# Attention output product as three fp32r products, with the orders of the engines laid out anew

**Profile.** One profiled execution on the slowest core, in us unless ns is written; L12 is line 12 of the kernel. 1 busy time (PEld: TensorE's weight loads), 2 busy tenths in 40 slices (PEclk: granted clock), 3 DMA queues, 4 the chain that ended last, 5 costly groups with the idle time before them and its releaser, 6 DMA issues.

```text
span 850.1 us, 11034 instructions
## 1 busy us (share of the span) xinstructions
PE 829.2 (98%) x3863; PEld 578.7 (68%) x3863; DVE 701.1 (82%) x1045; ACT 627.7 (74%) x819; POOL 19.9 (2%) x37
## 2 busy tenths in 40 slices
...
GB/s 244 93 1 49 1 1 2 0 50 51 0 1 49 2 0 50 15 35 14 7 0 1 1 149 0 40 11 2 0 38 79 2 34 1 1 1 2 1 32 69
DMA packets 10364, 23.98 MB, mean 28 GB/s; under 512 B 1182, under 2 KB 2120, under 8 KB 9544
## 3 DMA queue, kind: packets, MB, share of 16 engines
...
...
## 4 chain that ended last, share of the span: by engine, by line
PE 90%; DVE 5%; ACT 3%; issue 1%; ACTq 0%; DVEq 0%
PE bank L1257 19%; PE bank L1258 19%; PE bank L1259 18%; PE bank L1281 6%; PE bank L1388 4%; PE bank L1355 3%; PE bank L1285 3%; PE bank L1288 3%; PE bank L1364 2%; PE bank L1375 2%; PE bank L1326 1%; PE bank L1521 1%; PE bank L1439 1%; PE bank L1505 1%; PE bank L1403 1%; PE bank L1347 1%
## 5 line engine op out<-in xcount | busy, mean ns | idle before, releaser
L806 ACT ACT_TABLE_LOAD x88 | 112.9, 1283 | 1.6
L1257 PE MATMUL bank<-hl,W2h 128*128 128x512 f32 x256 | 110.5, 432 | 0.0
L1257 PE MATMUL bank<-x1l,W1h 128*128 128x512 f32 x256 | 109.9, 429 | 0.2
L655 ACT ACTIVATE HF<-bank,allvec 128x512 f32<-128x512 f32 x128 | 82.9, 686 | 36.5 <-PE bank L1259 33.1
L1258 PE MATMUL bank<-hh,W2l 128*128 128x512 f32 x256 | 100.5, 393 | 0.0
L1258 PE MATMUL bank<-x1h,W1l 128*128 128x512 f32 x256 | 100.4, 392 | 0.0
L1259 PE MATMUL bank<-x1h,W1h 128*128 128x512 f32 x256 | 100.3, 392 | 0.0
L1259 PE MATMUL bank<-hh,W2h 128*128 128x512 f32 x256 | 100.2, 392 | 0.0
L1257 PE MATMUL bank<-xl,WAh 128*128 128x512 f32 x192 | 82.1, 428 | 1.7 <-DVE xl L837 1.7
L947 DVE TENSOR_TENSOR hl<-HF,hh 128x1024 fp32r<-128x1024 f32 x64 | 80.3, 1255 | 2.2
L1258 PE MATMUL bank<-xh,WAl 128*128 128x512 f32 x192 | 76.1, 396 | 0.0
...
## 6 DMA issues: line engine op xcount, KB each, us to landing
...
```

The source lines that it names most:

```text
L655: act.activation(HF[:, j % 2, f % 2], slot(f"U{f}", L, t), ACT.Gelu_apprx_tanh, bias=col(L, "b1", f)).then_inc(S["h"], 1)
L806: act.preload_act_table_set(need)
L1257: pe.matmul(out, wh, l, start=start, stop=False)
```

**Starting point.**

| what | number |
|---|---|
| time, median of 3 | 851.78 us (850.87 to 852.17) |
| the profiled execution: time, span | 852.06 us, 850.1 us |
| TensorE (PE) matmuls busy | 829.2 us, 98% |
| VectorE (DVE) busy | 701.1 us, 82% |
| ScalarE (ACT) busy | 627.7 us, 74% |
| output product, lines of 128 fp32 records | 58.3 us |
| share of the chain that ended last on PE | 90% |
| granted TensorE clock, mean | 0.993 |

**Task.**

```python
for i in range(NUM_BLOCKS):
    residual = x
    q = x @ Wq[i] + bq[i]
    k = x @ Wk[i] + bk[i]
    v = x @ Wv[i] + bv[i]
    Q = jax.nn.elu(q) + 1.0
    K = jax.nn.elu(k) + 1.0
    KV = jnp.einsum('nsh,nsh->nh', K, v, precision='highest')
    Ksum = jnp.sum(K, axis=1)
    Z = 1.0 / (Q * Ksum[:, None, :] + 1e-06)
    V = Q * KV[:, None, :] * Z
    a = jax.nn.gelu(V @ Wo[i] + bo[i])
    a = jax.nn.gelu(a)
    x = _ln(a + residual, ln1_s[i], ln1_b[i])
    residual = x
    h = jax.nn.gelu(x @ W1[i] + b1[i])
    f = jax.nn.gelu(h @ W2[i] + b2[i])
    x = _ln(f + residual, ln2_s[i], ln2_b[i])
```

**Change tried.** The output product's two operands are split in high and low parts, as those of the other products are. `VH` lies over `Q`, `VL` over `V`, `WOh` over the place of `SS1`, `WOl` over `WO`. ScalarE gets steps `vh` (per tile) and `wo` (per layer), VectorE `vl` and `wo`. The sum of squares of the first norm is written over its own first half instead of into `SS1`, so the next tile's squares wait for the variance product of the tile before. `Q` of the next layer, and the load that lies over it, wait for the output product. All orders, the PSUM banks and the filler matmuls of the last stage are set anew.

```diff
 PE_ORDER = steps_of("""
-    K0:00 K1:00 K0:01 V0:00 Q0:00 Q1:00 V1:00 K1:01 Q0:01 Q1:01 V0:01 V1:01 Q0:02 K0:02 K1:02 V0:02 V1:02 Q1:02
-    K0:03 O0:00 O1:00 K1:03 O0:01 Q0:03 mean1:00 Q1:03 V0:03 V1:03 O1:01 var1:00 O0:02 O1:02 O0:03 O1:03
...
+    K0:00 K1:00 Q0:00 V0:00 Q1:00 V1:00 K0:01 K1:01 V0:01 Q0:01 Q1:01 V1:01 V0:02 K0:02 K1:02 K0:03 K1:03 Q0:02
+    Q1:02 Q0:03 V1:02 V0:03 O0:00 O1:00 V1:03 O0:01 Q1:03 O1:01 mean1:00 var1:00 O0:02 O1:02 O0:03 O1:03
...
 FILL = {(step, a, b): int(n) for w in """
-    pv:00*33 ao:00*29 ga:10*9 ms:11*24 f1:10*10 sct:10*15 var:02*23
+    pv:00*23 pv:01*19 ao:00*7 ga:10*9 tp:11*7 var:00*12 f1:10*6 sct:10*15 var:02*23
     """.split() for at, n in [w.split("*")] for step, a, b in steps_of(at)}
...
+    VH, VL = over("Q", 0, "VH", [P, KC, TOKENS], F32R), over("V", 0, "VL", [P, 2, KC, TW], F32R)
     for n in (1, 2):
         RS[n], SQ[n], SS[n] = sb(f"RS{n}", [P, TW]), sb(f"SQ{n}", [P, KC, TW]), sb(f"SS{n}", [P, TW])
         Y0[n], Y2[n] = sb(f"Y0{n}", [P, TW]), sb(f"Y2{n}", [P, TW])
+    WOh, WOl = over("SS1", 0, "WOh", [P, KC, D], F32R), over("WO", 0, "WOl", [P, KC, D], F32R)
...
+        if w == "o":
+            return [x[:, :, :].rearrange("p k n -> p (k n)") for x in (WO, WOh, WOl)]
...
-            after(sp, "vln", LAST - TILES + 1 + t)
+            after(sp, "o_mm", LAST - TILES + 1 + t)
             sp.dma_start(B[:, :, tile_slice(t)], x_0[:, :, tile_slice(t)]).then_inc(s_xo[t], 16)
...
+            if step == "vh":
+                after(act, "vdiv", u)
+                act.activation(VH[:, :, tile_slice(t)], V[:, t % 2], ACT.Copy).then_inc(S["vh"], 1)
...
-                after(act, f"ss{k}", u - 1)
+                after(act, "var_mm1" if k == 1 else "ss2", u - 1)
                 act.activation(SQ[k][:, :, :], R[k][:, t % 2], ACT.Square).then_inc(S[f"sq{k}"], 1)
...
                 if step == "q":
-                    after(dve, "vln", u - TILES)
+                    after(dve, "o_mm", u - TILES)
...
+            if step == "vl":
+                after(dve, "vh", u)
+                dve.tensor_tensor(VL[:, t % 2], V[:, t % 2], VH[:, :, tile_slice(t)].bitcast(F32),
+                                  ALU.subtract).then_inc(S["vl"], 1)
...
-                after(dve, f"var_mm{k}", u - 1)
-                dve.tensor_tensor(SS[k][:, :], SQ[k][:, 0], SQ[k][:, 1], ALU.add).then_inc(S[f"ss{k}"], 1)
+                if k == 2:
+                    after(dve, "var_mm2", u - 1)
+                dve.tensor_tensor(SQ[1][:, 0] if k == 1 else SS[2][:, :], SQ[k][:, 0], SQ[k][:, 1], ALU.add).then_inc(S[f"ss{k}"], 1)
...
             if step[0] == "O":
-                pe.wait_ge(s_stg["o"], 16 * (L + 1))
-                after(pe, "vdiv", u)
+                pe.wait_ge(s_wl["o"], L + 1)
+                after(pe, "vl", u)
                 for k in range(KC):
-                    mm = pe.matmul(out, WO[:, k, cols], V[:, t % 2, k], start=(k == 0), stop=(k == KC - 1))
+                    mm = three(out, WOh[:, k, cols], WOl[:, k, cols], VH[:, k, tile_slice(t)], VL[:, t % 2, k],
+                               k == 0, k == KC - 1)
                 mm.then_inc(S["o_mm"], 1)
...
-                pe.matmul(out, ones_inv[:, :], SS[n][:, :], start=True, stop=True).then_inc(S[f"var_mm{n}"], 1)
+                pe.matmul(out, ones_inv[:, :], SQ[1][:, 0] if n == 1 else SS[2][:, :], start=True,
+                          stop=True).then_inc(S[f"var_mm{n}"], 1)
```

More of the change, by code:

```diff
@@ L43 @@
 PE_ORDER = steps_of("""
-    K0:00 K1:00 K0:01 V0:00 Q0:00 Q1:00 V1:00 K1:01 Q0:01 Q1:01 V0:01 V1:01 Q0:02 K0:02 K1:02 V0:02 V1:02 Q1:02
-    K0:03 O0:00 O1:00 K1:03 O0:01 Q0:03 mean1:00 Q1:03 V0:03 V1:03 O1:01 var1:00 O0:02 O1:02 O0:03 O1:03
-    mean1:01 U0:00 U1:00 U2:00 var1:01 U3:00 U4:00 mean1:02 U5:00 U6:00 D0:00 U7:00 D1:00 var1:02 D2:00 mean1:03
-    U0:01 U1:01 D3:00 U2:01 U3:01 U4:01 mean2:00 D0:01 U5:01 U6:01 U7:01 D1:01 var1:03 D2:01 var2:00 U0:02 U1:02
-    U2:02 U3:02 D3:01 D0:02 U4:02 U5:02 mean2:01 U6:02 U7:02 D1:02 K0:10 K1:10 D2:02 var2:01 U0:03 Q0:10 Q1:10
@@ L49 @@
[L49 to L77, removed]
-    f.oh:00 c.o:31 f.ga:00 f.tx:10 f.tx:11 f.ms:00 c.var1:30 f.sc:10 f.qk:00 f.v:00 f.mask:00 f.sc:11 f.s:00
@@ new lines @@
+    Q1:02 Q0:03 V1:02 V0:03 O0:00 O1:00 V1:03 O0:01 Q1:03 O1:01 mean1:00 var1:00 O0:02 O1:02 O0:03 O1:03
+    mean1:01 U0:00 U1:00 U2:00 U3:00 U4:00 var1:01 U5:00 D0:00 U6:00 U7:00 D1:00 mean1:02 U0:01 U1:01 D2:00
+    var1:02 U2:01 U3:01 D3:00 D0:01 U4:01 U5:01 D1:01 mean2:00 U6:01 U7:01 D2:01 var2:00 mean1:03 U0:02 U1:02
+    U2:02 U3:02 U4:02 var1:03 U5:02 D3:01 D0:02 U6:02 D1:02 mean2:01 U7:02 K0:10 K1:10 D2:02 var2:01 D3:02 U0:03
+    V0:10 V1:10 Q0:10 mean2:02 Q1:10 K0:11 K1:11 V0:11 U1:03 V1:11 var2:02 U2:03 U3:03 Q0:11 Q1:11 D0:03 U4:03
@@ new lines @@
+    U5:03 U6:03 U7:03 O0:10 O1:10 D1:03 K0:12 K1:12 mean1:10 V0:12 V1:12 D2:03 var1:10 D3:03 Q0:12 O0:11 O1:11
+    Q1:12 mean2:03 U0:10 U1:10 U2:10 U3:10 U4:10 mean1:11 var2:03 U5:10 D0:10 U6:10 D1:10 U7:10 D2:10 var1:11
+    D3:10 K0:13 K1:13 V0:13 Q0:13 mean2:10 Q1:13 V1:13 U0:11 U1:11 U2:11 U3:11 U4:11 U5:11 U6:11 D0:11 U7:11
+    var2:10 D1:11 O0:12 O1:12 O0:13 O1:13 D2:11 mean1:12 D3:11 V0:20 var1:12 Q0:20 K0:20 mean2:11 V1:20 mean1:13
+    Q1:20 K1:20 U0:12 U1:12 U2:12 U3:12 U4:12 var1:13 U5:12 U6:12 D0:12 U7:12 D1:12 var2:11 D2:12 U0:13 U1:13
@@ new lines @@
+    D3:12 U2:13 U3:13 K0:21 K1:21 mean2:12 Q0:21 Q1:21 U4:13 V0:21 var2:12 V1:21 D0:13 U5:13 U6:13 U7:13 D1:13
+    O0:20 O1:20 O0:21 O1:21 D2:13 mean1:20 D3:13 mean1:21 var1:20 K0:22 Q0:22 K1:22 mean2:13 Q1:22 V0:22 var1:21
+    V1:22 U0:20 U1:20 U2:20 U3:20 var2:13 U4:20 U5:20 D0:20 U6:20 D1:20 U7:20 D2:20 Q0:23 Q1:23 V0:23 D3:20
+    V1:23 K0:23 K1:23 U0:21 U1:21 U2:21 U3:21 U4:21 mean2:20 U5:21 D0:21 U6:21 U7:21 var2:20 D1:21 O0:22 O1:22
+    O0:23 O1:23 D2:21 mean1:22 D3:21 K0:30 var1:22 K1:30 V0:30 mean1:23 mean2:21 Q0:30 Q1:30 V1:30 U0:22 U1:22
@@ new lines @@
+    U2:22 U3:22 U4:22 var1:23 U5:22 U6:22 D0:22 U7:22 D1:22 var2:21 D2:22 U0:23 U1:23 D3:22 U2:23 U3:23 K0:31
+    K1:31 mean2:22 Q0:31 Q1:31 V0:31 V1:31 U4:23 var2:22 U5:23 U6:23 U7:23 D0:23 D1:23 O0:30 O1:30 O0:31 O1:31
+    D2:23 mean1:30 D3:23 V0:32 var1:30 K0:32 Q0:32 K1:32 mean2:23 mean1:31 Q1:32 V1:32 U0:30 U1:30 U2:30 U3:30
+    U4:30 U5:30 U6:30 var2:23 D0:30 var1:31 D1:30 U7:30 D2:30 c.bp:00 c.kp:00 c.kp:01 D3:30 V0:33 K0:33 K1:33
+    mean2:30 V1:33 U0:31 U1:31 U2:31 U3:31 U4:31 U5:31 D0:31 var2:30 Q0:33 Q1:33 O0:32 D1:31 O1:32 U6:31 U7:31
@@ new lines @@
+    c.vp:00 c.vp:01 c.vp:02 c.vp:03 c.vp:04 mean1:32 D2:31 c.vp:10 var1:32 c.vp:11 c.vp:12 D3:31 O0:33 O1:33
+    c.vp:13 c.vp:14 mean2:31 U0:32 U1:32 U2:32 mean1:33 U3:32 U4:32 D0:32 var1:33 D1:32 U5:32 U6:32 U7:32
+    var2:31 c.mean0:00 D2:32 U0:33 U1:33 D3:32 U2:33 c.var0:00 c.mean0:10 D0:33 mean2:32 U3:33 c.q:00 U4:33
+    U5:33 c.s:00 var2:32 c.s:01 U6:33 D1:33 c.fifth:00 U7:33 c.var0:10 c.s:02 D2:33 c.s:03 D3:33 c.t:00
+    c.mean0:20 c.t:01 c.t:02 c.q:01 c.q:10 mean2:33 c.t:03 c.s:04 c.s:05 c.s:06 c.den:00 c.fifth:01 c.t:04
@@ new lines @@
+    c.var0:20 c.s:07 c.pv:00 c.t:05 c.t:06 c.q:11 var2:33 c.t:07 c.s:10 c.s:11 c.q:20 c.s:12 c.fifth:10 c.den:01
+    c.t:10 c.q:21 c.pv:01 c.s:13 c.s:14 c.t:11 c.t:12 c.o:00 c.t:13 c.s:15 c.s:16 c.o:01 c.mean0:30 c.fifth:11
+    c.t:14 c.s:17 c.t:15 c.t:16 c.den:10 c.s:20 c.t:17 c.s:21 c.var0:30 c.s:22 c.pv:10 c.fifth:20 c.den:11
+    c.t:20 c.t:21 c.var1:00 c.s:23 c.pv:11 c.t:22 c.q:30 c.q:31 c.t:23 c.s:24 c.s:25 f.tx:00 f.tx:01 c.den:20
+    c.fifth:21 c.t:24 c.pv:20 f.sc:00 c.t:25 c.s:26 c.s:27 c.s:30 c.o:10 c.t:26 c.s:31 c.t:27 c.o:11 c.den:21
@@ new lines @@
+    c.fifth:30 c.s:32 c.s:33 c.t:30 c.t:31 c.var1:10 c.pv:21 c.t:32 c.t:33 c.o:20 c.s:34 c.s:35 f.sc:01 c.s:36
+    c.s:37 f.col:00 c.fifth:31 f.tx:02 f.tx:03 c.den:30 c.pv:30 c.t:34 c.t:35 c.t:36 c.o:21 c.t:37 f.rank:00
+    f.rank:01 f.rank:02 c.den:31 f.rank:03 f.rank:04 f.rank:05 f.rank:06 c.pv:31 f.rank:07 c.var1:20 c.o:30
+    f.oh:00 c.o:31 f.ga:00 f.tx:10 f.tx:11 f.ms:00 c.var1:30 f.sc:10 f.qk:00 f.v:00 f.mask:00 f.sc:11 f.s:00
+    f.col:10 f.mask:01 f.s:01 f.tx:12 f.rank:10 f.tx:13 f.rank:11 f.tp:00 f.pv:00 f.rank:12 f.tp:01 f.rank:13
@@ L84 @@
+    f.rank:14 f.pv:01 f.rank:15 f.rank:16 f.rank:17 f.ao:00 f.oh:10 f.ms:01 f.ga:10 f.f1:00 f.ms:10 f.f2:00
+    f.f1:01 f.f2:01 f.qk:10 f.v:10 f.mask:10 f.mask:11 f.s:10 f.s:11 f.dn:00 f.tp:10 f.tp:11 f.pv:10 f.pv:11
+    f.sct:00 f.sct:01 f.ao:10 f.sct:02 f.sct:03 f.ms:11 f.var:00 f.var:01 f.f1:10 f.f2:10 f.f1:11 f.f2:11
+    f.dn:10 f.sct:10 f.sct:11 f.sct:12 f.sct:13 f.var:02 f.var:03
     """)
 ACT_ORDER = steps_of("""
-    wk:00 xh:00 wq:00 xh:01 wv:00 kexp:00 w1a:00 w1b:00 qexp:00 xh:02 kexp:01 qexp:01 w2:00 xh:03 vexp:00
@@ L87 @@
[L87 to L106, removed]
@@ L107 @@
-    c.pt:14 c.fifth:10 c.q:21 c.exp:15 c.dinv:10 c.exp:16 c.pt:15 c.exp:17 c.sq0:30 c.sq1:00 c.pt:16 c.pt:17
```

(64 more changed lines are left out.)

58 lines of the change are left out of this document (42 added, 16 removed).

**Effect.** Change in run time: +0.4%.

The changed kernel takes 854.69 us (852.53 to 856.70, 20 runs) against 850.98 us (850.32 to 852.58, 20 runs) for the kernel before: a ratio of 1.004, 95% interval 1.0033 to 1.0046. It is 3.7 us slower. The profiled execution has a span of 852.8 us and a mean granted clock of 0.986.

The account below looks back on a forecast made before the run. The prediction took TensorE to bound the layers, as long as VectorE and ScalarE keep feeding it. Its sum was 851.8 - 8.4 + 2 + 1, about 846 us, with 840.5 to 850.5 in 8 of 10 cases.

Parts of the forecast that it names:

- Six fp32r matmuls at 0.23 us in place of a 1.73 us fp32 step: Output steps on TensorE: 1.38 us each, saving 0.35 us on 32 steps, 11.2 us, of which 8.4 in layers 1 to 3.
- VectorE and ScalarE have room in layers 1 to 3: Layers 1 to 3: 26 of 190 us free on each engine, for some 20 and 17 us more over 16 tiles.
- The way that the forecast gave for ending slower: Layers: VectorE above 90 per cent delivers tiles late, 16 TensorE stalls of about 0.9 us, near 854 us; any slower end 0.10.
- The first layer loses its 2.8 us and 2 more: Layer 0: engines full, about 2.3 us more serial work behind V; its 2.8 us saving and some 2 us more lost.
- a little more: VectorE and ScalarE: extra work for four splits of the weights, beside some 20 and 17 us for the tiles; no figure given.
- new waits in layers 1 to 3, with the tail: Layers 1 to 3 and the tail laid out anew: 1 us of loss together.

**Why the prediction was wrong.**

The forecast was 846 us from 851.8, a gain; measured was 854.69 against 850.98, a loss of 3.7 us.

The main cause is one wait. Layer 1's `WO`, which ScalarE now has to round, was fetched behind 1 MB of W1, the fetch of W1 waited for the split of W2, and the new lists had moved that split from 31 us to 71 us. ScalarE stood 7.5 us at the rounding with the gelus behind it, TensorE stood 6.3 us, and then worked at half clock (0.43 us between starts instead of 0.23) for nearly 6 us more. With the load of `WO` issued ahead of W1's, and nothing else changed, the kernel took 846.59 us, 8.1 us less than the changed kernel; with the loads left alone and ScalarE's rounding put eight steps later it took 846.01 us, 8.7 us less. By the trace the wait and the slow stretch come to 9.4 us: TensorE's variance product begins at 81.70 us instead of the 75.21 of the kernel with the load moved, 6.5 us, and 2.9 us are lost at the lower clock.

Point by point:

- *Six fp32r matmuls at 0.23 us in place of a 1.73 us fp32 step save 0.35 us a step, 8.4 us in layers 1 to 3.* Right in the main. The step takes 1.38 us, and with the load moved and the product put back in fp32 the kernel is 8.1 us slower (854.65 against 846.59 us). By the traces of these two, 0.6 us of it are there at the first matmul with W1, behind all output steps of the first layer (68.83 against 68.25 us), and 8.0 us at the last one with W2 (640.56 against 632.56 us): layers 1 to 3 gave about 7.4 of the 8.4 us. TensorE was the bound there: in the changed kernel it waits 0.3 us in all between 100 and 600 us.
- *VectorE and ScalarE have room in layers 1 to 3.* Right. VectorE was busy 164.04 of 190 us between 250 and 440 us before and 174.72 after, and TensorE still 189.69. The way that the forecast gave for ending slower, VectorE above 90 per cent and each of 16 tiles 0.9 us late, had the load right (92 per cent in that stretch) and the stall wrong; that its 854 us lies next to the 854.69 measured is chance. Its price doesn't add up either: 851.8 - 8.4 + 2 + 16 x 0.9 is 860 us.
- *The first layer loses its 2.8 us and 2 more, because the split lies in series behind V.* Right in size, wrong in reason. The first matmul with W1 comes 2.7 us later than before (68.26 against 65.58 us). But in the new lists the first output product begins at 40.93 us with the splits and at 40.87 us with the product back in fp32 and all splits of V and `WO` left out, so the work in series delays it by next to nothing. Without the splits the first matmul with W1 comes later still, at 68.83 us, with TensorE idle for 6.2 us before the first variance product, where it is idle for 6.0 us in the changed kernel. The new lists cost this, 3.9 us in all by that run (854.65 against 850.77 us, with all that the change moved along with them). As the trace reads, projections are done earlier, TensorE's list has nothing left ahead of the variance product while the first norm is made, and a half-clock stretch follows; which moved step does it is open.
- *The splits of `WO` are "a little more" work on ScalarE, and new waits in layers 1 to 3, with the tail, get 1 us.* This is the step that failed. The forecast priced the four splits of `WO` by their own time alone (measured: 0.62 us each on ScalarE) and put the wait for their data at nothing; its 1 us was for later layers. The wait falls in layer 0, at 73 to 80 us, at the rounding of layer 1's `WO`, and costs 8 to 9 us. Both kernels' code showed all of its parts: a new reader of `WO` on an engine that works through a fixed list, the split of W2 moved from ahead of the fourth input tile to behind the attention gelus of the third tile, and the order of SyncE's loads unchanged.

So the sum reads: 850.8 before, + 3.9 for the new lists, - 8.1 for the product, + 8.1 for the wait: 854.7. Its terms are differences from one measured kernel to the next, so it adds up by itself; what each is for rests on the edits and the traces. Without the wait the change gains 4.2 us, where the forecast had 5.4. That the kernel without it, at 846.6 us, lands on the forecast of 846 is in part luck: the forecast started from a time 1 us higher.
